# Four broadcast copies of C issued at other places of a state-space unit

**Profiler page.** One profiled execution on the slowest core, in us unless ns is written; L12 is line 12 of the kernel. 1 busy time (PEld: TensorE's weight loads), 2 busy tenths in 40 slices (PEclk: granted clock), 3 DMA queues, 4 the chain that ended last, 5 costly groups with the idle time before them and its releaser, 6 DMA issues. The chain is left out here.

```text
span 7916.9 us, 160020 instructions
## 1 busy us (share of the span) xinstructions
PE 6425.1 (81%) x54519; PEld 4139.6 (52%) x54536; DVE 5296.1 (67%) x6243; ACT 4337.9 (55%) x7436; POOL 3614.9 (46%) x4198
## 2 busy tenths in 40 slices
PE   5777777777777777777777789799998769999996
PEld 2333333333333333333333344599998438888883
DVE  3888888888888888888888578311122336666663
ACT  3777777777777777777777211233333124444441
POOL 0888888888888888888888100000000000000000
PEclk8999898899999988999999999999999979999998
DMA  1111111111111111111111100100000262222226
GB/s 70 57 57 57 57 57 57 57 57 57 57 57 58 57 57 57 57 57 57 57 57 57 59 5 0 39 13 1 15 4 3 95 210 64 64 63 62 64 64 191
DMA packets 303277, 452.93 MB, mean 57 GB/s; under 512 B 32556, under 2 KB 161964, under 8 KB 298428
## 3 DMA queue, kind: packets, MB, share of 16 engines
q1 hardware_dynamic: 265392, 371.36, 14.2%
q10 hardware_dynamic: 37420, 76.33, 2.8%
HBM read 330.15 MB, written 117.47 MB: 57 GB/s over the span
## 5 line engine op out<-in xcount | busy, mean ns | idle before, releaser
L707 DVE TENSOR_TENSOR_SCAN mamba_h<-mamba_decay,mamba_carry,mamba_inject 128x512 f32<-128x512 f32 x2048 | 2471.3, 1258 | 513.7 <-PE mamba_inject L419 287.5
L807 POOL TENSOR_TENSOR mamba_h<-mamba_h,mamba_c_rep 128x512 f32<-128x512 f32 x2048 | 2607.6, 1273 | 160.4
L419 PE MATMUL mamba_inject<-sb_ident,mamba_prod 128*128 128x128 f32 x8200 | 1324.2, 297 | 652.9 <-DVE mamba_h L707 462.1
L598 ACT ACTIVATE mamba_decay<-mamba_dt_rep,sb_a_log 128x512 f32<-128x512 f32 x2052 | 1434.8, 713 | 743.4 <-DMA mamba_dt_rep<-dt_kept 401.4
L419 PEld LDWEIGHTS mamba_inject<-sb_ident,mamba_prod 128*128 128x128 f32 x8200 | 1003.7, 151 | 1511.9 <-DVE mamba_h L707 944.7
L799 POOL TENSOR_TENSOR mamba_carry<-mamba_h,mamba_zero 128x1 f32<-128x1 f32 x2048 | 880.3, 430 | 314.7 <-DVE mamba_h L707 314.3
L1214 PEld LDWEIGHTS sweep_bank<-sweep_run,sb_sweep 128*128 128x128 f32 x9000 | 1005.5, 191 | 4.2 <-DVE sweep_run L1253 2.5
L1214 PE MATMUL sweep_bank<-sweep_run,sb_sweep 128*128 128x128 f32 x9000 | 1006.3, 273 | 0.0
L590 ACT ACTIVATE mamba_prod<-mamba_dtu_t,mamba_b_t 128x256 f32<-128x256 f32 x2056 | 969.2, 496 | 0.0
L1864 ACT ACTIVATE spectral_g<-spectral_g_bank 128x1024 f32<-128x1024 f32 x512 | 524.5, 1024 | 616.2 <-PE spectral_g_bank L1828 616.0
L1847 DVE COPY spectral_g<-spectral_g_bank 128x1024 f32<-128x1024 f32 x512 | 626.9, 1224 | 349.4 <-PE spectral_g_bank L1828 338.5
(11 more groups left out here) (255 smaller groups left out, 6618.3 us busy)
## 6 DMA issues: line engine op xcount, KB each, us to landing
mamba_dt_rep<-dt_kept SPq DMA_DIRECT2D x520, 256.0 KB
mamba_c_rep<-c_kept ACTq DMA_DIRECT2D x259, 256.0 KB
dt_kept<-mamba_dt SPq DMA_DIRECT2D x65, 512.0 KB, 2.8
y_within<-spectral_y SPq DMA_DIRECT2D x264, 64.0 KB, 2.0
spectral_y_t<-y_within SPq DMA_DIRECT2D x66, 256.0 KB, 3.8
yhat<-spectral_z SPq DMA_DIRECT2D x33, 512.0 KB, 2.8
uhat<-forward_shared SPq DMA_DIRECT2D x8, 2048.0 KB, 14.0
spectral_a<-uhat SPq DMA_DIRECT2D x32, 512.0 KB
```

The costliest lines, as they stand in the source:

```text
L419: mm = nc.tensor.transpose(inject[:, n % 3, C * t:C * (t + 1)], prod[:, j % 2, t, k].rearrange("p n c -> p (n c)"), consts["ident"][:])
L598: nc.scalar.activation(decay[:, n % DECAYS], dt_rep[:, k], ACT.Exp, scale=neg_a[:, n:n + 1]).then_inc(decayed, 1)
L707: nc.vector.tensor_tensor_scan(h[:, PARTS * (b % 3) + k], decay[:, n % DECAYS], inject[:, n % 3], carry[:, v, n:n + 1], ALU.mult, ALU.add) ...
L807: nc.gpsimd.tensor_tensor(h[:, at], h[:, at], c_rep[:, j], ALU.mult).then_inc(weighed, 1)
```

**Starting point.**

| what | us |
|---|---|
| median of 3 runs (lowest, highest) | 7915.34 (7914.07, 7920.69) |
| the profiled execution: time, span | 7919.05, 7916.9 |
| first to last product with the copies of C (GpSimd) | 173.1 to 4385.2 |
| busy in the span: TensorE (PE), VectorE (DVE), ScalarE (ACT), GpSimd (POOL) | 6425.1, 5296.1, 4337.9, 3614.9 |
| mean transfer rate of the span | 57 GB/s |

**Computes.**

```python
u = silu(conv(xi) + conv_b)
x_dbl = u @ W_x.T
dt = softplus(x_dbl[..., :dt_rank] @ W_dt.T + b_dt)
Bs = x_dbl[..., dt_rank:dt_rank + D_STATE]
Cs = x_dbl[..., dt_rank + D_STATE:]
A = -exp(A_log)
def step(h, inp):
    dt_t, B_t, C_t, u_t = inp
    dA = exp(dt_t[..., None] * A)
    h = dA * h + (dt_t * u_t)[..., None] * B_t[:, None, :]
    return h, einsum('bdn,bn->bd', h, C_t)
h0 = zeros((B, d_inner, D_STATE))
_, ys = scan(step, h0, ...)
y = ys + u * D_skip
out = y * silu(z) @ W_out.T
```

**Modification.** The copies of C for one unit were issued by ScalarE at places 13, 27 and 28 of the unit ahead and at place 2 of the unit itself. They are now issued at 13 and 19 of the unit ahead and at 1 and 5 of the unit itself. Ahead of the loop two copies are issued instead of three, and the counts that are awaited at the end follow. What is copied, and what each copy waits for, stay.

```diff
--- before.py
+++ after.py
@@ -608,7 +608,7 @@
             act_exp(0, first=True)
             act_ln(0)
             keep_c(0)
-            for j in range(QUADS - 1):
+            for j in range(2):
                 spread_c(0, j)
             for half in range(2):
                 copy_dtu(0, half, first=True)
@@ -634,10 +634,10 @@
                                 make_prod(U, q, n // 8 + 1, ON_ACT[a])
                             else:
                                 make_prod(V, vq, 0, ON_ACT[a])
-                        if n == 2:
-                            spread_c(U, 3)
-                        if n in (13, 27, 28):
-                            spread_c(V, (13, 27, 28).index(n))
+                        if n in (1, 5):
+                            spread_c(U, 2 + (1, 5).index(n))
+                        if n in (13, 19):
+                            spread_c(V, (13, 19).index(n))
                         if n == 5:
                             act_silu(V, vq)
                         if n == 9:
@@ -654,7 +654,7 @@
                         if n == 21:
                             act_order(4 * i + (q + 2), wq)
             for j in range(QUADS):
-                act.wait_ge(c_loaded[j], 16 * (4 * PAIRS + (j < QUADS - 1)))
+                act.wait_ge(c_loaded[j], 16 * (4 * PAIRS + (j < 2)))
 
         @block.vector
         def _(dve):
```

**Outcome.** New time over old: 0.9701, so faster.

The kernel after the change takes 7680.9 us (median of 4 runs, 7654.81 to 7696.05) against 7914.7 us, a ratio of 0.9701 with a 95% interval of 0.968 to 0.9722. That is 234 us, or 3.65 us for each of the 64 units. The profiled execution took 7654.81 us, the fastest of the four. The whole difference lies in the mixer: the last product with a copy of C starts at 4122.9 us instead of 4385.2, and the first still starts at about 174.

The account below looks back on a forecast made before the run. VectorE was taken to pace the mixer's 64 units of about 66 us, standing still once per unit behind transfers. A gain of 64 x 2.7 = 173 us from 7914.7 us gave 7743 us, range 7650 to 7865.

Parts of the forecast that it names:

- the chain: Mixer, once per unit: ScalarE waits 6.3 us for dt's copies, TensorE 4.5 us for silu, VectorE's scans 4.2 us for inject matmuls.
- the copy moved from place 2 to 5: Fourth copy of C in a unit: claimed to leave the stretch; each copy inside costs dt's last copy about 2.6 us.
- the copy moved from 28 to 1: Third copy of C: claimed to follow the decay using dt's sixth copy, so still sharing with dt's last two.
- eleven copies that become nine or ten: Copies of dt and C in the stretch, 256 KB each: claimed dt is complete 2.6 to 5.2 us earlier.
- The copy at place 19: Second copy of C, issued in the unit ahead: claimed to begin just as dt's copies do, probably running mostly ahead of them.
- strongest counter-case: Copies at 19 and 1 delay dt's first and sixth copies, 1 us per unit beyond the gain: 7980 us; slower 0.08.
- 2.7 us per unit: Counted gain in each of the mixer's 64 units, 173 us in all, from at most 4.2 us of the scans' wait.
- GpSimd's limit: Mixer: GpSimd, busy 3614.9 of 4212 us, has only 9 us of slack per unit and follows closely, holding the gain down.

**Why the prediction was right, and where its reasoning was off.**

"The stretch" below is the time from the store of dt to the landing of the last of dt's eight copies.

- **The direction and the chain were right.** The prediction said that copies of C beside those of dt make dt's last copies late, that ScalarE's decays and then its silu wait for them, that TensorE waits for silu, and that VectorE's scans wait for the transposing (inject) matmuls behind that. From before to after, the waits per unit fell from 6.2 to 2.7 us, from 4.4 to 1.8 us and from 4.1 to 0.4 us. The main cause is the sharing of transfer engines: while dt's copies moved, C's moved 0.56 MB beside them before the change and 0.12 MB after it (one unit each), and all of them together took about four of 16 engines' time. With the old places kept, and C's copies only spread over more engines, the kernel took 7664.5 us, as fast as the changed one (7680.9) and not as slow as the old one (7915).

- **The credit went to the wrong copy.** The prediction said without reserve that the copy moved from place 2 to 5 leaves the stretch, and held that the copy moved from 28 to 1 still shares with dt's last two. It is nearly the reverse. With 5 put back to 2 nothing changed (ratio to before 0.9698 against 0.9701): already in the old kernel 15 of that copy's 132 packets moved beside dt's copies, and the rest behind them. With 1 put back to 28 about 190 of the 234 us were lost (7879.7 us). At 28 that copy is issued 19 us behind the store of dt, in the middle of dt's copies, and moves wholly beside them; at 1 it is issued some 24 us behind the store, and not quite half of it moves before dt is complete. The step that failed was to count copies as inside or outside by where they are issued, without asking how much of each is transferred before the last copy of dt lands: the prediction counted eleven copies that become nine or ten, and the unit shows ten that become eight and a half. That the time still fell into the range is in part luck, since what one copy was credited with too much another earned.

- **The copy at place 19 costs what it nearly earns.** The prediction had it running mostly ahead of dt's copies, and so cheap. It runs ahead of them, but beside the store of dt that they all wait for: the store lands after 4.9 us instead of 2.8. With this copy alone back at 27 the kernel took 7719.0 us, so its move is worth only 0.5 us per unit: worked out, 2.6 us saved less 2.1 us lost. The prediction's strongest counter-case feared this collision, but at dt's first copies; the store was the victim, and the loss did not outweigh the gain.

- **The size was under-counted, because the clock was left out.** The prediction summed 2.7 us per unit; 3.65 was measured by the medians, 4.1 in the profiled execution. In the profile silu moved by 2.6 us, about as counted. Another 1.2 us per unit is put down to TensorE's clock: after the old wait of 4.4 us its projection ran mostly at half clock (1071 ns for each matmul record, 668 after the change). The price comes from the old kernel: with three filler matmuls in that wait, and nothing else changed, it took 7841.1 us instead of 7920.5 with silu as late as ever. The last 0.3 us or so of the profiled difference is not accounted for; the four executions of the kernel after differ by 0.6 us per unit.

- **GpSimd's limit, for which the prediction held the gain to 2.7 us per unit, did not yet bite.** The unit became 4.1 us shorter in the profile. GpSimd's busy time in the 3000 us from 1000 to 4000 us rose from 2577 to 2788 us, so little slack is left there. VectorE's wait for the inject matmuls is nearly used up as well (0.4 us per unit), and with the old places and wider copies of C the unit is no shorter (61.8 us against 61.6 in the profiled executions).

**To carry to other kernels.**

When transfers seem to share a rate, look at the busy share of the transfer engines before moving issues about: here 100 GB/s at 2 tenths busy meant that a few engines did the work, and a wider outermost dimension of C's copies gave as much (7664.5 us) as moving their issues (7680.9). To tell which of several copies delays another, count the bytes that each queue moves before the last one that is waited for, not the places of issue. When a copy is moved out of one stretch, look at what lies at its new place, above all a small store that many later copies wait for. And price a wait of TensorE together with the half-clock work behind it (here 1.2 us per unit behind a wait of 4.4 us), since removing the wait gives back both.

**What the runs showed of the hardware.**

- Copies of 256 KB with an outermost dimension of 4 run at about 98 to 100 GB/s and take about 26% of 16 engines' time, together (13.3% and 13.0%) as alone (25.9%), while the store of 512 KB reaches 389 GB/s. One such copy beside that store lengthens it from 2.8 to 4.9 us, although by itself it takes only about a quarter of the engines' time.
- Issues of transfers on ScalarE's queue run ahead of its arithmetic: the copy written after the products of place 27 was issued at 2004.03 us in the kernel before, while the products of places 24 to 27 ran from 2003.78 to about 2008 us.
- A copy of C that was issued while dt's copies moved began late: in the kernel after the one issued at 2033.78 us moved its first packet at 2037.4, 3.6 us later, while the one issued at 2042.85, with no other copy in flight, began at 2044.2, 1.3 us later. Where a copy of C moved beside dt's, the two queues shared evenly (100 and 99 packets in 4 us, with that copy back at place 28).
- Three more matmuls per unit made the kernel 1% faster (7841.1 against 7920.5 us), because the projection behind TensorE's wait then ran mostly at 2.4 GHz (708 ns for each matmul record against 1071).
